# Attention and expert layer on one core: a prologue with its transfers, relative keys and scores in another order

### What does this kernel compute?

```python
def attn(x, ...):                       # x = layernorm(input)
    q, k, v = split_heads(x @ Wqkv.T + bqkv)
    scores = q @ k.T * SCALE
    dist = clip(i - j, -64, 64) + 64
    scores = scores + einsum('bhid,ijd->bhij', q, rel_k_emb[dist])
    threshold = top_k(scores, 32)[0][..., -1:]
    attn = softmax(where(scores < threshold, -inf, scores))
    v_curr, res = v, 0
    for i in range(3):
        a_v = attn @ v_curr
        if i == 0:
            a_v = a_v + einsum('bhij,ijd->bhid', attn, rel_v_emb[dist])
        v_curr = a_v
        res = res + sigmoid(alphas)[i] * v_curr
    return merge_heads(res) @ Wout.T + bout

x = x + attn(...)
y = layernorm(x)
x = x + y @ base_w.T + base_b + 2 * einsum('bsr,erd,bse->bsd', y @ lora_A, lora_B, softmax(y @ router_w.T + router_b))
```

### What does the change do?

The loads of x come as five transfers (two tiles first) and those of the weights as three (one pair first, the others between the prologue's band transfers). The constants are loaded in slot 0, after pair 1's skew read, the output and expert weights at the end of slot 0. TensorE runs twelve matmuls on a constant tile first. Relative keys of pairs 0, 1 and 2 and scores of pairs 0 and 1 are formed ahead of slot 0; the first band is filled and sent in halves. The layer norm's first part is two tiles, its second fourteen. The sums with constants (rcol, relv, clipv) move from VectorE to GpSimd, in slot 0; the alphas' sigmoid goes from after the first search to after the second. In slots 0 to 3 GpSimd adds the odd head's skew ahead of the band's fill. The diff, cut to its core:

```diff
-        GROUPS = TILES // 4
+        XGROUPS = [(0, T), (T, 4)] + [(a, a + 4) for a in range(4, TILES, 4)]
 
         @block.sync
         def _(sp):
-            for g in range(GROUPS):
-                sp.dma_start(x_sb[:, 4 * g:4 * g + 4, :], x_d[2 * g:2 * g + 2].rearrange("b (t p) d -> p (b t) d", p=P)
-                             ).then_inc(x_in[g], 16)
+            def load_weights(a, e, semaphore):
+                sp.dma_start(wqkv[:, a:e, :], wqkv_d[:, a * 3 * P:e * 3 * P].rearrange("p (h c) -> p h c", h=e - a)
+                             ).then_inc(semaphore, 16)
+
+            for g, (a, e) in enumerate(XGROUPS):
+                sp.dma_start(x_sb[:, a:e, :], x_d[a // T:e // T].rearrange("b (t p) d -> p (b t) d", p=P)).then_inc(x_in[g], 16)
                 if g == 0:
-                    sp.dma_start(wqkv[:, 0:2, :], wqkv_d[:, 0:2 * 3 * P].rearrange("p (h c) -> p h c", h=2)).then_inc(w_in, 16)
-            sp.dma_start(wqkv[:, 2:NP, :], wqkv_d[:, 2 * 3 * P:].rearrange("p (h c) -> p h c", h=NP - 2)).then_inc(w_in2, 16)
-            sp.wait_ge(made, MADE)
+                    load_weights(0, 1, w_in)
+            sp.wait_ge(made, 2)
             for i in range(2):
                 dst = bass.AP(band_d[i].tensor, DYN, [[2 * ROW, P], [ROW, 2], [1, P]])
                 sp.dma_start(dst, zeros[:, 0:2 * P].rearrange("p (h c) -> p h c", h=2)).then_inc(scratch_zero, 16)
-            for dst, src in ((relvc[0:DH, :], relvc_d), (relvc[DH:P, :], relvc_d),
-                             (relv[:, 0, :], relv_d[0:P, :]), (relv[:, 1, :], relv_d[1:VOCAB, :]),
-                             (edge[:, 0, :], relv_d[P:P + 1, :].to_broadcast([P, DH])),
-                             (edge[:, 1, :], relv_d[0:1, :].to_broadcast([P, DH])),
-                             (al[0:DH], alphas_d[0:1, :].rearrange("o (h c) -> o h c", h=NP).to_broadcast([DH, NP, ORDER])),
-                             (al[DH:P], alphas_d[1:2, :].rearrange("o (h c) -> o h c", h=NP).to_broadcast([DH, NP, ORDER]))):
-                sp.dma_start(dst, src).then_inc(late_in, 16)
-            sp.wait_ge(scratch_zero, 16 * 2)
...
+            def load_constants():
+                for dst, src in ((al[0:DH], alphas_d[0:1, :].rearrange("o (h c) -> o h c", h=NP).to_broadcast([DH, NP, ORDER])),
+                                 (al[DH:P], alphas_d[1:2, :].rearrange("o (h c) -> o h c", h=NP).to_broadcast([DH, NP, ORDER])),
+                                 (relvc[0:DH, :], relvc_d), (relvc[DH:P, :], relvc_d),
+                                 (relv[:, 0, :], relv_d[0:P, :]), (relv[:, 1, :], relv_d[1:VOCAB, :]),
+                                 (edge[:, 0, :], relv_d[P:P + 1, :].to_broadcast([P, DH])),
+                                 (edge[:, 1, :], relv_d[0:1, :].to_broadcast([P, DH]))):
+                    sp.dma_start(dst, src).then_inc(late_in, 16)
...
+                    if p == 0:
+                        sp.wait_ge(scratch_zero, 16 * 2)
...
+                if q == 0:
+                    load_constants()
                 if on(q + 2):
                     p = q + 2
                     for h in range(2):
-                        sp.wait_ge(band_filled, p + 1)
+                        sp.wait_ge(band_filled, p + 2 if p else h + 1)
...
+                if q == -2:
+                    load_weights(1, 3, w_in2)
                 if q == -1:
+                    load_weights(3, NP, w_in3)
+                if q == 0:
                     load_wout()
-                if q == 2:
                     load_ffn()
...
+            def fill_first(h):
+                pool.wait_ge(band_saved, h + 1)
+                edges = bass.AP(band[0][:].tensor, h * T * DYN + FILL, [[2 * T * DYN, P], [2 * P - 1, 2], [0, FILL]])
+                beyond = bass.AP(band[0][:].tensor, h * T * DYN, [[2 * T * DYN, P], [FILL + 2 * P, 2], [1, FILL]])
+                nc.gpsimd.tensor_scalar(beyond, edges, 1.0, 1.0, ALU.mult, ALU.mult).then_inc(band_filled, 1)
...
+            def constants():
+                pool.wait_ge(cols_in, 16)
+                pool.wait_ge(late_in, 16 * 8)
+                for t in range(T):
+                    nc.gpsimd.tensor_scalar(rcol[:, :, t], bqkv[:, :, 2], relvc[:, t:t + 1], 1.0, ALU.add,
+                                            ALU.mult).then_inc(relv_done, 1)
+                    nc.gpsimd.tensor_tensor(relv[:, t, :], relv[:, t, :], edge[:, t, :], ALU.subtract).then_inc(relv_done, 1)
+                nc.gpsimd.tensor_tensor(clipv[:], edge[:, 1, :], edge[:, 0, :], ALU.subtract).then_inc(relv_done, 1)
...
+                if on(q) and q < 4:
+                    add_skew(2 * q + 1)
+                if on(q + 2) and q > 0:
                     fill_band(q + 2)
-                if on(q):
+                if q >= 4:
                     add_skew(2 * q + 1)
...
+                if q == 0:
+                    constants()
...
+            fill_first(0)
+            fill_first(1)
+            fill_band(1)
+            add_skew(0)
+            fill_band(2)
+            for q in range(0, PAIRS - 1):
...
             save_xnT(0)
             act.wait_ge(cols_done, 1)
             save_queries(0)
+            save_band(0)
+            save_scores(0)
             act.wait_ge(var_done, 2)
-            nc.scalar.activation(std[:, 4:TILES], mv[:, 4:TILES, 1], ACT.Sqrt).then_inc(std_done, 1)
-            for q in (-2, -1):
-                save_band(q + 2)
-                if on(q + 1):
-                    save_scores(q + 1)
-                save_queries(q + 3)
-            act.wait_ge(late_in, 16 * 8)
-            nc.scalar.activation(al[:], al[:], ACT.Exp, scale=-1.0).then_inc(alpha_exp, 1)
-            act.wait_ge(relv_done, 2 * T + 1)
+            nc.scalar.activation(std[:, T:TILES], mv[:, T:TILES, 1], ACT.Sqrt).then_inc(std_done, 1)
+            nc.scalar.activation(heat[:, 0:1], ones[:, 0:1], ACT.Exp).then_inc(heated, 1)
+            save_queries(1)
+            save_band(1)
+            save_scores(1)
+            save_queries(2)
+            save_band(2)
             for q in range(0, PAIRS):
-                slot(q)
-                if 0 <= q < GROUPS - 1:
+                if q == 0:
+                    ramp(0)
+                    exponent(0)
+                    act.wait_ge(late_in, 16 * 8)
+                    nc.scalar.activation(al[:], al[:], ACT.Exp, scale=-1.0).then_inc(alpha_exp, 1)
+                    save_queries(3)
+                else:
+                    slot(q)
+                if q == 1:
+                    act.wait_ge(relv_done, 2 * T + 1)
+                if 0 <= q < len(XGROUPS) - 1:
...
-            moments(0, 4)
+            moments(0, T)
             dve.wait_ge(std_done, 1)
-            normal_rows(0, 4)
+            normal_rows(0, T)
             dve.wait_ge(relk_in, 32)
             own(nc.vector.tensor_scalar(relkt[:, 0, :], relk[:, 0:P], relk[:, P:VOCAB], None, ALU.subtract))
             nc.vector.tensor_scalar(relkt[:, 1, :], relk[:, 1:VOCAB], relk[:, 0:1], None, ALU.subtract).then_inc(relk_done, 1)
             dve.wait_ge(cols_in, 16)
             nc.vector.tensor_scalar(kcol[:], bqkv[:, :, 1], SCALE, None, ALU.mult).then_inc(cols_done, 1)
-            moments(4, TILES)
+            moments(T, TILES)
             dve.wait_ge(std_done, 2)
-            normal_rows(4, TILES)
-            dve.wait_ge(late_in, 16 * 8)
-            for t in range(T):
-                nc.vector.tensor_scalar(rcol[:, :, t], bqkv[:, :, 2], relvc[:, t:t + 1], None, ALU.add).then_inc(relv_done, 1)
-                nc.vector.tensor_tensor(relv[:, t, :], relv[:, t, :], edge[:, t, :], ALU.subtract).then_inc(relv_done, 1)
-            nc.vector.tensor_tensor(clipv[:], edge[:, 1, :], edge[:, 0, :], ALU.subtract).then_inc(relv_done, 1)
...
-                if g == 0:
+                if g == 1:
...
-                pe.wait_ge(xnT_saved, b // 2 + 1)
+                pe.wait_ge(xnT_saved, [g for g, (a, e) in enumerate(XGROUPS) if a <= T * b][-1] + 1)
...
-                if p == 2:
+                if p == 1:
                     pe.wait_ge(w_in2, 16)
+                if p == 3:
+                    pe.wait_ge(w_in3, 16)
...
-                if on(q + 2):
+                if on(q + 2) and q > 0:
                     relative_keys(q + 2)
-                if on(q + 1):
+                if on(q + 1) and q > 0:
                     scores(q + 1)
...
+            pe.wait_ge(made, 1)
+            for i in range(12):
+                mm(ps_d[:, 0:P], ones[:], ones[:], start=True, stop=True)
             pe.wait_ge(made, MADE)
             normal_columns(0)
             queries_and_keys(0)
-            for q in (-2, -1):
-                relative_keys(q + 2)
-                if on(q + 1):
-                    scores(q + 1)
-                queries_and_keys(q + 3)
-            pe.wait_ge(relv_done, 2 * T + 1)
+            relative_keys(0)
+            scores(0)
+            queries_and_keys(1)
+            relative_keys(1)
+            scores(1)
```

(42 more changed lines are left out.)

### What did one profiled run look like?

How to read it: one execution, slowest core, us unless ns; L and a number is a source line. 1 busy time by engine, 2 the same in 40 slices (tenths; PEclk the granted TensorE clock), 3 DMA queues, 4 the chain that set the end, 5 groups by cost and what they waited for, 6 DMA issues and landing times.

```text
span 713.0 us, 20948 instructions
## 1 busy us (share of the span) xinstructions
PE 659.8 (93%) x5780; PEld 512.2 (72%) x5780; DVE 679.7 (95%) x2820; ACT 618.9 (87%) x1767; POOL 547.0 (77%) x978
## 2 busy tenths in 40 slices
PE   4368999999999999999999999999999999999796
PEld 3256777777777777777787777777777777777574
DVE  6899999999999999999999999999999999999953
ACT  4578899989999899989999899998999899998753
POOL 1588888778878788878877788778878788787840
PEclk9769999999999999999999999999999999999998
DMA  6745545544454454544454545454545454445212
GB/s 197 176 127 139 148 124 163 161 126 144 142 155 133 132 154 130 157 142 143 133 155 128 156 137 153 123 158 129 153 135 161 133 146 136 140 146 151 70 44 59
DMA packets 148338, 98.72 MB, mean 138 GB/s; under 512 B 10624, under 2 KB 147968, under 8 KB 148096
## 3 DMA queue, kind: packets, MB, share of 16 engines
q1 hardware_dynamic: 147920, 97.32, 47.2%
q10 hardware_dynamic: 304, 0.08, 0.0%
HBM read 45.59 MB, written 51.77 MB: 137 GB/s over the span
## 4 chain that ended last, share of the span: by engine, by line
DVE 77%; issue 9%; PE 5%; POOL 4%; DMA 2%; ACT 2%; SPq 0%; ACTq 0%; DVEq 0%; POOLq 0%
DVE top L722 40%; DVE work L728 34%; POOL s_sb L330 2%; DMA band_scratch<-zeros 1%; PE ps_p L947 1%; DVE rinv L709 1%; ACT a_sb L477 1%; PE ps_y L967 1%; POOL xn L372 1%; DMA band_scratch<-band 1%; DVE stats L744 0%; DMA skew<-band_scratch 0%; DVE xn L798 0%; DVE x_sb L737 0%; POOL wk L351 0%
## 5 line engine op out<-in xcount | busy, mean ns | idle before, releaser
L722 DVE MAX8 top<-work 128x8 f32<-128x256 f32 x768 | 285.6, 415 | 0.0
L728 DVE MATCH_REPLACE8 work<-top,work 128x256 f32<-128x256 f32 x512 | 206.5, 413 | 0.0
L330 POOL TENSOR_TENSOR s_sb<-s_sb,pen 128x512 f32<-128x512 f32 x127 | 161.9, 1275 | 39.5 <-ACT pen L467 38.3
L335 POOL TENSOR_SCALAR a_sb<-a_sb,rinv 128x256 f32<-128x256 f32 x254 | 118.7, 478 | 55.2 <-DVE rinv L709 54.8
L477 ACT ACTIVATE a_sb<-s_sb,nmax 128x256 f32<-128x256 f32 x256 | 128.2, 501 | 34.9 <-POOL s_sb L330 26.9
L467 ACT ACTIVATE pen<-s_sb,limit 128x256 f32<-128x256 f32 x254 | 116.4, 511 | 24.2 <-POOL limit L317 24.0
L305 POOL TENSOR_TENSOR s_sb<-s_sb,skew 128x384 f32<-128x384 f32 x128 | 128.3, 1003 | 4.3 <-DMA skew<-band_scratch 4.3
L947 PE MATMUL ps_p<-aT,rows 128*64 128x256 f32 x1024 | 125.3, 386 | 1.3 <-issue 0.5
L728 DVE MATCH_REPLACE8 work<-top,s_sb 128x256 f32<-128x256 f32 x256 | 103.2, 412 | 0.0
L722 DVE MAX8 top<-s_sb 128x8 f32<-128x256 f32 x256 | 94.7, 413 | 5.0 <-POOL s_sb L305 5.0
L855 PE MATMUL ps_a<-ident,a_sb 128*128 128x128 f32 x512 | 84.9, 289 | 13.8 <-POOL a_sb L335 13.8
(11 more groups left out here) (166 smaller groups left out, 1310.7 us busy)
## 6 DMA issues: line engine op xcount, KB each, us to landing
skew<-band_scratch SPq DMA_DIRECT2D x128, 192.0 KB, 2.7
diag_scratch<-a_sb SPq DMA_DIRECT2D x128, 192.0 KB, 3.1
band_scratch<-band SPq DMA_DIRECT2D x128, 191.0 KB, 3.7
diag<-diag_scratch SPq DMA_DIRECT2D x128, 128.0 KB, 2.2
wqkv<-in_wqkv SPq DMA_DIRECT2D x1, 1152.0 KB, 8.3
x_sb<-in_x SPq DMA_DIRECT2D x4, 256.0 KB, 4.7
wout<-in_wout SPq DMA_DIRECT2D x1, 512.0 KB, 5.7
out<-xn SPq DMA_DIRECT2D x1, 512.0 KB, 3.3
```

The costliest lines, as they stand in the source:

```text
L330: nc.gpsimd.tensor_tensor(s_sb[g % 4][:], s_sb[g % 4][:], pen[g % 2][:], ALU.subtract).then_inc(pen_added, 1)
L335: nc.gpsimd.tensor_scalar(a_sb[g % 3][:, t, :], a_sb[g % 3][:, t, :], rinv[g % 2][:, t:t + 1], 1.0, ALU.mult, ALU.mult).then_inc(normed, 1)
L722: nc.vector.max(m[:, t, 8 * n:8 * n + 8], src).then_inc(top_step, 1)
L728: nc.vector.match_replace(work[t][:, n % 2, :], m[:, t, 8 * n:8 * n + 8], src, LOW).then_inc(top_step, 1)
```

### How long did it take before?

| | us |
|---|---|
| Time before, median of 3 runs (712.02 to 713.99) | 712.65 |
| The profiled execution's own time | 714.7 |
| Its span | 713.0 |
| VectorE (DVE) busy | 679.7 (95%) |
| TensorE matmul (PE) busy | 659.8 (93%) |
| ScalarE (ACT) busy | 618.9 (87%) |
| GpSimd (POOL) busy | 547.0 (77%) |
| Start of the first search (DVE, MAX8 of s_sb) | 21.08 |
| Granted TensorE clock over the span | 0.98 |

### What did the forecast say?

VectorE was taken to bound the kernel, 679.7 of 713.0 us busy, mostly in the top-32 search. 712.65 - 3.5 (earlier first search) + 1.0 (stalls) = 710.1; forecast 709.8 us, range 707.8 to 712.3.

### What happened to the run time?

Change in run time: +0.58%.

The changed kernel takes 717.08 us (median of 5 runs, 716.44 to 717.92) against 712.65 (711.84 to 713.99): ratio 1.0058, 95% interval 1.0043 to 1.0073, 4.4 us slower.

What follows compares the result with a forecast made beforehand.

Steps and rivals of the forecast that it cites:

- The time follows the start of the first search, plus new gaps among the searches: VectorE's top-32 searches: no input comes late by much once they run, so time follows their start, then 21.1 us, and new gaps.
- The compute chain to band 0 shortens by 3 us, and the first half of the band leaves at 9.9: From first x rows to band fill: 0.4 landing, 1.0 VectorE, 0.5 transpose and copy, 1.1 warm matmuls and half-wise fill.
- The skew of the first head is in by 15.5: Opening transfers: after the first half band leaves at 9.9 us, its skewed read was to have landed by 15.5.
- The first search starts near 17.6 us, 3.5 us earlier: VectorE's start: GpSimd adds skew 0 only after filling band 1, near 16.6 us, so the search starts near 17.6.
- These 3.5 us come off the median of 712.65: In the forecast's sum, the earlier first search was subtracted in full: 712.65 - 3.5 + 1.0 = 710.1 us.
- The constants stall searches by 1.0 us: Searches 2 and 3: constants land near 28 us, alphas wanted near 27.7, GpSimd waits before normalising head 0; 1.0 us charged.
- The way to the slower side: Constants land at 31 us, VectorE waits over 3, next exponent held another 1.5: 714.5 us; slower was given 0.06.

### Why was the prediction wrong?

The forecast was 709.8 us, 2.9 us faster; the changed kernel is slower by 4.4 us (ratio 1.0058, 1.0043 to 1.0073), because two groups of transfers were put behind others in SyncE's program, and what needs them waited: the weights of pairs 1 and 2 (one transfer of 384 KB), and the eight constants. With the weights alone put back to the front the kernel took 1.0018 of the time before, with the constants alone 1.0035, with both 0.9989 (0.9977 to 1.0001). Both together take back 0.0069, or 4.9 us, all of the loss.

Point by point:

- *The time follows the start of the first search, plus new gaps among the searches.* Right: VectorE is busy 679.0 us against 679.7, and the traces differ in its idle time. The lateness against the second trace of the kernel before is 1.4 us at the first search, 4.7 at the third, 6.3 at the fifth and 6.7 at the last.
- *The compute chain to band 0 shortens by 3 us, and the first half of the band leaves at 9.9.* Right: its write was issued at 10.27, against a band filled at 13.31 and written at 13.80 before. It could have been more: the first transposes had their input at 5.23 and began at 6.33, as the twelve constant-tile matmuls put ahead of them took until 6.53. With the constants alone put back these took 4.33 us instead of 5.49, with nothing changed ahead of them, and the transposes began at 5.21.
- *The skew of the first head is in by 15.5.* A slip in the sum: 9.9 with the two rows it names, 3.57 and 2.59, makes 16.1. It did not matter, as band 1 came later still.
- *The first search starts near 17.6 us, 3.5 us earlier.* This step failed. It started at 21.34, against 21.08 and 19.99 in two traces of the kernel before. The order was seen (GpSimd fills band 1 before it adds skew 0), but band 1's fill was put at 16.6 and ended at 20.35. Of these 3.75 us, 1.84 are the wait for pair 1's weights: issued at 11.20 instead of 10.8, they took 4.0 us to land instead of the assumed 2.7, and TensorE began pair 1 at 15.34 instead of 13.5. The other 1.9 are the way from there to the fill, 5.01 us instead of 3.1. TensorE, idle for 5.07 us, worked at a granted clock of 0.50 (the 1.2 GHz level), so queries and keys took 1.19 and 1.06 us instead of 0.70 and 0.59, and the relative keys 1.23 instead of 0.72. With the gap filled by 20 matmuls of a constant tile the clock stayed full and the same way took 3.56 us, so the clock costs 1.45 and the way itself was put 0.45 too short. With those weights issued right behind x, the search did start at 16.84.
- *These 3.5 us come off the median of 712.65.* The start of 21.08 was read from one execution of 714.7 us, 2 us above that median. The second trace, of 711.47, has 19.99, so up to 1.1 of the 3.5 us may not have been there to gain.
- *The constants stall searches by 1.0 us.* Mis-sized: VectorE waited 2.40 us for the alphas and then 0.99 for the exponent that GpSimd and ScalarE had held up, 3.39 us in all. Both waits are gone with the constants put back; a further one of 0.46 us, a head later, is not (0.37 there). The forecast had pair 1's skewed read issued near 21 and the constants, right behind it, landed at 28. The read went out at 23.93, as band 1 was late, and the last constant landed at 34.37, 10.4 us behind it instead of 7. So 2.9 us of the lateness came from band 1, since one in-order program issues both, and 3.4 from the transfers themselves, of which the last took 5.27 us to land. A further 0.69 us went to the second head, whose skew GpSimd added only after filling band 2.
- *The way to the slower side (constants landed at 31 us, over 3 us of wait and 1.5 for the next exponent, 714.5 us)* had the right mechanism for the constants, but kept the early first search, which was lost too. Its own terms add up to about 714.0.

The low clock by itself does not carry the result: with the gap filled the first search came 2.4 us earlier (1.4 of it by the clock), the wait for the alphas grew from 2.4 to 3.6 us, and the time was 715.78 us, 1.0054 (1.0032 to 1.0075) of the time before.

Nor was the early start to be had by moving the transfers back. With weights and constants both in front, band 0's write took 5.20 us to land and the first search started at 19.31; the skewed read went out at 15.76, against 13.12 with the weights alone in front. With the weights in front and the constants behind the first skewed read the search started at 16.84 with no wait for the alphas, but band 1's write went out at 19.29 instead of 15.88 and the read of it at 25.38 instead of 19.26; the third head waited 2.72 us, and the kernel took 1.0004 (0.9991 to 1.0017). In each of the three places tried for the constants, something on the chain stood behind them: for the 4.6 us of their issue, and for the landing of the last two, behind which the DMA engines moved some 20 GB/s for about 2 us.

The Trainium skill, page "DMA: Bandwidth & Descriptors", section "Queues, rings and completion order", says that SyncE's transfers share one ring on each of the 16 DMA engines and that descriptors on a ring are taken in order. The traces fit it: the same 384 KB of weights took 4.0 us to land in the change and 5.8 us with the constants issued ahead. The Trainium skill's page "TensorE: Matmul & The Clock Gate", Part 1, has an idle TensorE fall from 2.4 to 1.2 GHz, as the 0.70 us and, after 5.07 us idle, 1.19 us of the same matmuls show here.

What stays open: how the 4.4 us divide between the two placements beyond the ratios above, since each shifts the other; why the two one-row loads are slow; and what costs some 0.9 us between the fifth search, which with both transfers early was 0.4 us ahead of the second trace of the kernel before, and the seventh, 0.5 us behind it. Not tried were issuing the constants from another engine and loading those two rows in another way, and undoing the other parts of the change (the band in halves, GpSimd's order, the constant-tile matmuls, the early output weights): with both placements undone they come to 0.9989 together, and what each is worth is not known.

### What carries over to other kernels?

When transfers are put "in order of need" on one issuing engine, that order must hold for the waits as well: a load that needs nothing, placed behind one that waits for computed data, inherits that data's lateness. Price each move twice, once for what now comes later and once for what the moved issues (about 0.6 us each on SyncE here) and their landing delay. An earlier start of the bounding engine is worth only what the inputs of its next steps leave of it: 2.4 us at the first search, with the gap of TensorE filled, left the time at 1.0054 against 1.0058.

### What did the runs show of the hardware that was not expected?

- Eight small constants (0.5 to 32 KB each) took SyncE 4.6 us to issue, and issued ahead of 384 KB of weights they were followed by a landing of 5.8 us instead of 4.0.
- Copying one row of 64 numbers to 128 partitions (32 KB) took 3.6 to 5.7 us to land in the changed kernel and its variants, where a 32 KB load with a row for each partition took 1.8 to 2.6. From 30 to 32 us in the changed kernel, with two such copies in flight and 894 KB issued behind them, the DMA engines were 8% busy at 20 GB/s. The cause was not tested.
- The same kernel, traced twice, had its first search at 21.08 and 19.99 us and its waits for the exponent at 4.4 and 2.1 us; the medians of the kernel before in three sets of runs were 712.65, 711.28 and 711.81. One trace of each kernel is too little to explain a difference of 1 or 2 us.
